# Linear attention on Trainium2: residual in a tile of its own, the last sums of a batch moved into the next step's core

### What does this kernel compute?

```python
h = _layernorm(x) * (1 + ca) + sa
x = x + ga * _L1_attn_ref(h, ...)

def _L1_attn_ref(x, norm1_w, wq, wk, wv, gk_w1, gk_w2, gk_b, wg, gnorm_w, wo, ffn_norm_w, w_gate, w_up, w_down):
    ...
    def step(S, inp):
        qc, kc, vc, gc = inp
        b = jnp.cumsum(gc, axis=-2)
        qe = qc * jnp.exp(b)
        A = jnp.einsum('bhik,bhjk->bhij', qe, kc * jnp.exp(-b)) * mask
        o = jnp.einsum('bhck,bhkv->bhcv', qe, S) + jnp.einsum('bhij,bhjv->bhiv', A, vc)
        ...
    h = rmsnorm(x, norm1_w)
    x = x + _gla(h, wq, wk, wv, gk_w1, gk_w2, gk_b, wg, gnorm_w, wo)
    h2 = rmsnorm(x, ffn_norm_w)
    ffn = jax.nn.silu(h2 @ w_gate) * (h2 @ w_up) @ w_down
    return x + ffn
```

### What was edited?

The residual x gets a tile of its own, shared by both lanes, in place of the lane's value tile. ScalarE's copy of the values no longer waits for the last sums. The last sums of a batch are done one step later, after the second own-block sums of the next step's core (`ahead` is the batch that was `back` one step before); for the last batch they stay at the end of the ninth step. On the SyncE queue the store follows them, then the load of the residual of `back`; the first input of the sparse stage is loaded before that, its first weights in the ninth step.

```diff
+        residual = m.sb("residual", [P, TILES, D])
...
-                self.x = self.v
+                self.x = residual
...
+            ahead = None
             for now, back, coming, later in steps():
-                if now:
-                    load_residual(*now)
-                if back:
-                    store(*back)
+                if ahead:
+                    store(*ahead)
                 if now and not later and not coming:
                     following.load(sp)
+                if back:
+                    load_residual(*back)
+                if not now:
+                    following.load_weights(sp)
+                ahead = back
                 if now and now[1] + 1 < B // 2:
                     sp.wait_ge(now[0].x1_done.sem, now[0].x1_done.done(now[1]))
                     load_input(now[0], now[1] + 1)
+            store(*ahead)
             sp.wait_ge(lanes[0].y_stored.sem, lanes[0].y_stored.done(B // 2 - 1))
...
-
-                    act.wait_ge(ln.y_done.sem, ln.y_done.before(i, 1))
                 nc.scalar.activation(ln.vg[:, :, t, :], ln.X[:, t % 2, :].rearrange("p (h n) -> p h n", h=2), ACT.Copy).then_inc(ln.vg_used.sem, 1)
...
+            ahead = None
             for now, back, coming, later in steps():
...
                     hidden(*back, 1)
                 if now:
                     own_blocks(*now, 1)
+                if ahead:
+                    last_sum(*ahead)
                 if back:
                     hidden(*back, 2)
...
                 if coming:
                     decay_minima(*coming)
-                if back and (coming or not now):
+                if not now:
                     last_sum(*back)
                 if now:
                     out_low(*now)
...
                 if now:
                     add_out(*now)
-                if back and now and not coming:
-                    last_sum(*back)
                 if coming:
                     decay_queries_keys(*coming)
                 if now:
                     second_norm(*now)
                 if later:
                     moments(*later)
+                ahead = back
...
     def load(self, sp):
         sp.dma_start(self.x, self.io["x3"][0:S, :].rearrange("(t p) d -> p t d", p=P)).then_inc(self.x_loaded, 16)
+
+    def load_weights(self, sp):
         for u in range(self.units):
             sp.dma_start(self.raw[u], self.io["sp_in"][:, u, :]).then_inc(self.w_loaded[u], 16)
```

### What did one profiled run look like?

How to read it: one execution, slowest core, us unless ns; L and a number is a source line. 1 busy time by engine, 2 the same in 40 slices (tenths; PEclk the granted TensorE clock), 3 DMA queues, 4 the chain that set the end, 5 groups by cost and what they waited for, 6 DMA issues and landing times. The chain is left out here.

```text
span 2554.4 us, 44878 instructions
## 1 busy us (share of the span) xinstructions
PE 2424.0 (95%) x15716; PEld 2123.1 (83%) x15716; DVE 1908.1 (75%) x4702; ACT 1285.9 (50%) x2871; POOL 341.0 (13%) x331
## 2 busy tenths in 40 slices
PE   7999999999999999999999899987999999789997
PEld 5999999999999999999998788874777667668887
DVE  6777777777777777777777777876677776469997
ACT  3555555555555555555555333334555555245553
POOL 6600000000000000000220233331222222120000
PEclk9999999999999999999999999996999999899999
DMA  5312112112111121121210111121001110121111
GB/s 177 132 55 70 52 48 77 52 47 76 54 73 50 50 77 49 50 77 51 100 66 25 36 54 34 46 62 65 29 32 40 44 32 20 48 72 36 54 38 46
DMA packets 83577, 146.78 MB, mean 57 GB/s; under 512 B 6456, under 2 KB 60136, under 8 KB 83312
## 3 DMA queue, kind: packets, MB, share of 16 engines
q1 hardware_dynamic: 79920, 133.44, 14.7%
q0 software_dynamic: 3520, 11.54, 1.4%
HBM read 61.02 MB, written 16.83 MB: 30 GB/s over the span
## 5 line engine op out<-in xcount | busy, mean ns | idle before, releaser
L781 ACT ACTIVATE att_probs<-att_probs,att_neg_top 128x128 f32<-128x128 f32 (+3 forms) x512 | 283.3, 555 | 265.8 <-DVE att_neg_top L840 262.8
L840 DVE CUSTOM_DVE_ANT_0 att_probs<-att_work,keep_causal 128x128 f32<-128x128 f32 (+3 forms) x512 | 227.5, 487 | 73.5 <-PE att_work L67 62.6
L72 DVE TENSOR_TENSOR att_probs_tl<-att_work,att_probs_th 128x384 fp32r<-128x384 f32 (+1 forms) x384 | 206.0, 591 | 4.4 <-ACT att_probs_th L793 4.4
L65 PE MATMUL attf_proj<-moef_first_hTh,attf_staged 128*128 128x512 f32 x512 | 200.8, 392 | 3.9 <-DVE att_vl L72 2.6
L67 PE MATMUL attf_proj<-moef_first_hTh,attf_staged 128*128 128x512 f32 x512 | 202.4, 395 | 0.0
L66 PE MATMUL attf_proj<-moef_first_hTl,attf_staged 128*128 128x512 f32 x512 | 202.0, 395 | 0.0
L761 ACT ACTIVATE att_qkTh<-attf_proj 128x512 fp32r<-128x512 f32 x256 | 148.8, 587 | 88.4 <-PE attf_proj L67 88.4
L793 ACT ACTIVATE att_probs_th<-att_work 128x384 fp32r<-128x384 f32 (+1 forms) x384 | 174.1, 532 | 23.7 <-PE att_work L669 23.4
L72 DVE TENSOR_TENSOR att_qkTl<-attf_proj,att_qkTh 128x512 fp32r<-128x512 f32 x256 | 164.9, 682 | 19.1 <-ACT att_qkTh L761 19.1
L669 PE MATMUL att_work<-keep_ident,att_probs 128*128 128x128 f32 x1280 | 164.3, 276 | 9.9 <-DVE att_probs L848 9.8
L848 DVE TENSOR_SCALAR att_probs<-att_probs,att_inv_total 128x128 f32<-128x128 f32 (+3 forms) x512 | 170.0, 396 | 4.5
(11 more groups left out here) (541 smaller groups left out, 7206.9 us busy)
## 6 DMA issues: line engine op xcount, KB each, us to landing
attf_staged<-moef_arena SPq DMA_DIRECT2D x128, 512.0 KB, 2.9
attf_x_in<-in_x_dram SPq DMA_DIRECT2D x8, 512.0 KB, 5.5
attf_raw<-in_wqk_dram POOLq DMA_DIRECT2D x16, 256.0 KB, 3.2
attf_x_res<-in_x_dram SPq DMA_DIRECT2D x8, 512.0 KB, 5.0
x<-attf_raw SPq DMA_DIRECT2D x8, 512.0 KB, 3.2
moe_residual<-x SPq DMA_DIRECT2D x8, 512.0 KB, 4.3
x<-moey_rows SPq DMA_DIRECT2D x8, 512.0 KB, 3.2
spf_residual<-x SPq DMA_DIRECT2D x8, 512.0 KB, 4.6
```

Of the source, the lines that this page charges most:

```text
L65: nc.tensor.matmul(out, still[0], moving[0], start=start, stop=False, **kw)
L72: return nc.vector.tensor_tensor(out, whole, high.bitcast(F32), ALU.subtract)
L781: nc.scalar.activation(row, row, ACT.Exp, bias=neg_top[:, i:i + 1], scale=-1.0, accum_out=total[:, i:i + 1]).then_inc(exp_done.sem, 1)
L840: nc.vector.tensor_tensor_reduce(out=probs[:, off[i]:off[i + 1]], in0=work[:, bank, col:col + n], in1=keep["causal"][:, S - n:S], scale=-s ...
```

### What were the times without the change?

| | |
|---|---|
| time, median of 3 | 2557.46 us (2555.81 to 2558.82) |
| profiled execution | 2556.1 us, span 2554.4 us |
| mean granted TensorE clock | 0.979 |
| PE busy | 2424.0 us (95%) |
| DVE busy | 1908.1 us (75%) |
| ACT busy | 1285.9 us (50%) |
| POOL busy | 341.0 us (13%) |
| stretch 1745 to 2275 us, PE busy | 467.55 of 530 us, granted clock 0.94 |
| stretch 1745 to 2275 us, DVE busy | 368.56 of 530 us |
| stretch 1745 to 2275 us, ACT busy | 263.38 of 530 us |

### What happened to the run time?

The kernel needs nearly the same time, 0.17% more.

The changed kernel takes 2561.2 us (median of 20 runs, 2557.11 to 2565.5), the kernel before 2556.83 us beside it (median of 20). The ratio is 1.0017, 95% interval 1.0011 to 1.0023: slower by 4.4 us.

A forecast was written before the change was run, and what follows sets the result against it. TensorE was taken to set the pace where the change acts. Gains of 2.7 us in six regular steps and 1.1 us before the second norm sum to 3.8 us: 2557.5 to 2553.7 us, within 2547.5 to 2558.5.

The forecast's parts named there:

- 2.45 us fit there at no cost: Next step's core: VectorE idles 3.36 us before the third hidden product, so both moved last sums fit there free.
- The gain of 2.7 us in the regular steps: Head norm to output projection: low half no longer behind the last sum; six steps at 0.45 us each.
- The gain of 1.1 us before the second norm: Last attention step: last sum no longer stands before the second norm, for which TensorE idles 6.21 us; 1.1 us back.
- The strongest way to the other side: Drain: five sparse weight loads come late, hold up ScalarE ahead of the last hidden unit, cost 10 us, giving 2564 us.

### Why was the prediction wrong?

**What was forecast.** A gain of 3.8 us, from 2557.5 to 2553.7 us, within 2547.5 to 2558.5. Measured: 2561.2 us against 2556.83, ratio 1.0017 (1.0011 to 1.0023). Time and direction both missed.

**The cause of the loss.** The last sums are two VectorE instructions on 128x1024 elements: times the gate, plus the residual. They were moved into the core of the next step, the stretch where the attention's own-block sums run beside the hidden products of the feed-forward part. GpSimd is at work on operands in SBUF there, and VectorE and GpSimd take turns by whole instructions. The gate product went from 1.21 to 2.14 us and the residual sum from 1.23 to 2.19; GpSimd's low half of a hidden unit beside them went from 1.32 to 2.26 us, its next product from 2.42 to 3.39. Both delays reach TensorE, which waits 8.4 us for hidden products where it waited 4.2, and 6.2 us for GpSimd's low halves where it waited 3.4. The stage grew by 4.84 us. With GpSimd's two row products cut to 8 elements in both kernels, the same change made the stage 5.03 us shorter (444.72 against 449.75 us, 0.6 us of it a dip of the clock that only the trace of the longer one has) and the kernel 5.2 us faster by the medians (2552.46 against 2557.68). A GpSimd product put beside the last sums in their old place stretched the gate product to 2.47 us and made the kernel 7.0 us slower, though nothing waited for it.

The Trainium skill, "SBUF — State Buffer", section "SBUF: two separate sides", states this as a rule: a VectorE instruction with two inputs in SBUF and a GpSimd instruction that reads SBUF contend for one shared pair of ports, which is "an exclusive lock, not a bandwidth split". The traces agree: the gate product, GpSimd's low half and the residual sum each ended 1.08 to 1.15 us after the one that they had waited for, and GpSimd's product of 2.42 us ended 2.27 us after it.

**The step that failed: "2.45 us fit there at no cost".** The forecast compared VectorE's idle time of 3.36 us before the third hidden product with the durations that the sums had in another stretch, where GpSimd was idle for 33.48 us. The gap was measured rightly; the durations did not hold in it. 4.33 us do not fit in 3.36, and the third hidden product came 0.84 us later behind the second (5.81 instead of 4.97 us). What GpSimd does at the destination has no term in the forecast. GpSimd had the 2.42, 1.32 and 2.42 us products almost back to back there, and the trace of before even held a small case of the same thing. GpSimd, then VectorE, in the kernel before:

```profile
2052.05 1.29 POOL L1805 TENSOR_TENSOR spff_actl<-gla_t,spff_acth 128x512 fp32r<-128x512 f32 x1 [33.48 <-ACT spff_acth L2123]
```

```profile
2052.20 1.15 DVE L141 SCALAR_TENSOR_TENSOR glal_ln_tmp<-glal_ln_tmp,glal_ln_v 128x4 f32<-128x4 f32 x1
```

A VectorE instruction on 4 elements, 0.16 us elsewhere in the same Newton steps, takes 1.15 us and ends at 2053.35, with GpSimd's at 2053.34.

**The gain of 2.7 us in the regular steps: the mechanism was right, and so was its size.** The forecast put 0.45 us per step for a low half that no longer stands behind the last sum. TensorE's waits for the low half of the transposed rows fell from 1.8 us to none, and the output projection's first matmul started 0.25 us behind the matmul ahead of it instead of 0.68. With the long GpSimd products cut in both kernels, a step at full clock took 57.99 us against 58.45: 0.46 us gained. In the changed kernel with the full products the gain is covered by a loss: its steps at full clock take 59.57 us, 1.6 us more than with the products cut, part of it GpSimd's own lengthened work.

**The gain of 1.1 us before the second norm: right.** TensorE's wait there is 5.1 us instead of 6.2.

**The strongest way to the other side: the wrong one.** It named late sparse weights, at a cost of 10 us. Their loads did start 27 us later than before (2240.66 against 2213.31, where about 2232 had been put), but ScalarE read them at 2249.98 without waiting. The loss came from inside the regular steps.

**The new tile.** With the tile alone, and the last sums in their old place, the kernel took 2556.46 us beside 2555.99, ratio 1.0004 (0.9996 to 1.0013): no part in the loss, and no gain. ScalarE's wait for the last sum, which that kernel leaves out, was not what held TensorE; VectorE's order was.

**What stays open.** TensorE's listed waits add up to 4.1 of the 4.84 us by which the stage grew. The rest was not pinned down, and neither was the 1.00 us by which the part behind the stage grew (301.02 against 300.02 us); with the tile of its own alone it took 300.75 us already. Where and why the clock dips in a step was not tried either. It wasn't tried whether another place in the step gives the gain with the full GpSimd work.

### What carries over to other kernels?

An idle gap on VectorE is room only for instructions at the speed they have in that gap. Before moving a VectorE instruction that reads two SBUF operands, lay GpSimd's timeline over the destination: each of the two engines may wait out a whole instruction of the other, and both delays go on to whoever reads their results. The sign of such a stretch in a profile is a longer busy time at the same count of instructions, with no idle time and no releaser shown; compare the mean duration of the moved instruction before and after first.

### What was not expected of the hardware?

- The blocked instruction keeps a remainder of about its own length: 128x1024 fp32 sums of 1.21 to 1.23 us ended 1.08 to 1.09 us after GpSimd's instruction, GpSimd's low half of 1.32 us ended 1.14 to 1.15 us after VectorE's, and its product of 2.42 us ended 2.27 us after. The delay depends on how much of the other's instruction is left, not on the size of the blocked one: GpSimd's product cut to 8 elements took 0.21 us alone and 1.18 us when it stood behind the gate product.
- VectorE instructions that take one operand from PSUM (`gla_X` lies there) were not stretched beside the same GpSimd work. The masked scores (L2265) took 1.21 us while GpSimd's 3.39 us product ran, and the hidden product (L2334) 0.67 us:

```profile
2066.72 1.21 DVE L2265 TENSOR_TENSOR gla_area<-gla_X,gla_tri 128x1024 f32<-128x1024 f32 x1
```

- The delays carry on: with GpSimd behind by about a microsecond, its next products met the state updates, six 128x256 instructions, which took 4.73 us instead of 4.00.
